# The RWKV stage written out: norm, transposes and projections of batch b+3 beside the recurrence of batch b

## The chip, the core and the metric

The kernel runs on one core of a Trainium2 chip (trn2). The core has a matrix engine (TensorE, PE in the profile; PEld are its weight loads), VectorE (DVE), ScalarE (ACT), GpSimd (POOL) and SyncE (SP), which here only issues transfers. Each engine works through its own instructions in the order in which they were written, and waits on semaphores for the others. The metric is the device time of one execution in microseconds (us).

## What is computed

Eight batches of 512 tokens with 128 channels go through four stages: attention, a mixture of eight experts, an RWKV stage, and the experts again. Each stage adds its result to the running x. The change lies in the third, whose reference is, cut to what matters:

```python
x = x + rwkv(layernorm(x))
# rwkv(x): xx is x moved on by one token
k = einsum('btc,dc->btd', x * mix_k + xx * (1 - mix_k), Wk)   # v, r alike
kc = exp(minimum(k, 60)).transpose(0, 2, 1)
kv = kc * v.transpose(0, 2, 1)
# dconv: weights exp(time_decay) ** distance for older tokens, exp(time_first) for the own one
wkv, wk = dconv(kv), dconv(kc) + 1e-8
out = sigmoid(r) * (wkv / wk).transpose(0, 2, 1)
return einsum('btc,dc->btd', out, Wo)
```

The kernel takes the convolution as a recurrence over the tokens (a scan with a decay `lam` per channel), and the sigmoid as 1 / (1 + exp(-r)), whose denominator is multiplied into that of the division.

## The kernel before

X holds all tokens in SBUF: 32 tiles of 128 tokens by 128 channels, four to a batch. `build_rwkv` is the stage; before it comes `build_experts`, behind it the second `build_route`, with a barrier of all engines on both sides. Inside the stage each engine has its own program.

**Lead-in.** SP loads the experts' results `yg` in four pieces of eight tiles and then, on the same queue, nine weight tensors (`w_in`). GpSimd adds `yg` to X (L1267) and works out the inverse deviations (`norm_scale`, L780 and L781). VectorE takes the statistics (L66, L69) and writes the normalised tokens `xn` (L770), a quarter of the tokens at a time (`normalise_tokens`). PE transposes them into PSUM (L1354), ScalarE copies them to `xT` (L1320). Only after all 32 tiles does VectorE prepare the weights (L1396 to L1404), and only after all eight copies does PE start the projections.

**Recurrence.** `batches` calls a `body` once a batch on each engine: two batches at the front, a loop over pairs, two at the end. PE makes k, v and r of batch b+2 in the PSUM buffer `ps[:, b % 2]`, two matmuls each (current and previous token, L1362 and L1363), and after them the output product of batch b (L1375). VectorE makes `kv` (L1425), the scans `sk` and `sv` (L1426, L1428), the reciprocal of the batch before (L1413), the clamp of the next k, `kmin` (L1408), and the residual add of the batch two back (L1418). ScalarE makes `kc` = exp (L1327), `fkc` (L1331), exp(-r) in `er` (L1333), `er1` (L1335) and `fkv` (L1339). GpSimd makes `dn` (L1289), adds the epsilon (L1291), multiplies by `er1` to `dr` (L1296), makes `num` (L1303) and the output `o` of the batch before (L1278).

**What waits for what.** `kv(b)` needs `kc(b)` and v; `kc(b)` needs the clamp; `dn` needs `fkc` and `sk`; the reciprocal needs `dr`; `o` needs the reciprocal and `num`; the output product needs `o`. All buffers of the recurrence are double, by b % 2.

Of the kernel before, what the change touches and what calls it, by code (L numbers as in the profile page):

```python
# [4 lines left out]
F32 = mybir.dt.float32  # L5
# [7 lines left out]
P = 128  # L13
B = 8
# [1177 lines left out]
def build_rwkv(nc, X, yg, y_dram, xn, ident, mv, rstd, stats, half, time_decay, time_first, mix_k, mix_v, mix_r,  # L1192
# [4 lines left out]
    def batches(engine, body):  # L1197

        for u in range(2):
            body(u, 0, u, True, False)  # L1200
        with engine.Fori(1, B // 2 - 1) as i:
            for u in range(2):
                body(i * 2 + u, i, u, False, False)
        for u in range(2):
            body(B - 2 + u, B // 2 - 1, u, False, True)

    with ExitStack() as ctx:
# [14 lines left out]
        ops = ctx.enter_context(nc.psum_tensor("rwkv_out", [P, 2, T], F32))  # L1222
# [15 lines left out]
        got = [sem(f"gathered{q}") for q in range(LN)]  # L1238
# [4 lines left out]
        pch, vch, ach, lam_s = (sem(n) for n in ("pool_steps", "dve_steps", "act_steps", "lam_ready"))  # L1243

        pool_go = sem("pool_goes")
        block = ctx.enter_context(nc.Block())

        @block.sync
        def _(sp):
            for q in range(LN):  # L1250
                sp.dma_start(yg[:, LNT * q:LNT * q + LNT, :],
                             y_dram[LNT * P * q:LNT * P * (q + 1), :].rearrange("(t p) d -> p t d", p=P)).then_inc(got[q], 16)
            for k, w in enumerate((Wk_b, Wv_b, Wr_b, Wo_b)):
                sp.dma_start(wraw[:, k, :], w).then_inc(w_in, 16)
# [205 lines left out]
```

## Time and profile before

| | us |
|---|---|
| median of 3 runs (lowest to highest) | 995.96 (995.39 to 998.67) |
| the profiled execution, its own time | 996.77 |
| its span, first to last instruction | 995.0 |
| RWKV stage: lead-in, 648.88 to the first `kv` | 33.4 |
| RWKV stage: first to eighth `kv` | 58.0 |
| RWKV stage: eighth `kv` to the last residual add | 15.8 |

The profile has one execution. Its timelines name, for each instruction or merged run of them, the start from the span's first instruction, the time to its end, the engine, the line of the kernel, the operation, what it writes and reads, and in brackets how long the engine was idle before and what ended that. An instruction can start before the one in front of it on its engine has ended, so the distance from start to start is what a further instruction costs. PEclk is the granted TensorE clock as a share of full speed.

### The profile page before, as it was taken

The page shows a single profiled execution, that of the slowest core. Times are in us where ns is not written, and L with a number is a line of the kernel's source. Part 1 is how long each engine was busy: PE and PEld are TensorE (multiplying, and loading weights), DVE is VectorE, ACT ScalarE, POOL GpSimd, SP SyncE. Part 2 cuts the span into 40 slices and gives each one's busy share as a digit, 9 for nine tenths or more (in the row PEclk, how much of TensorE's full clock was granted, in tenths as well). Part 3 has the DMA queues.
Part 4 walks back from the last instruction along what each step waited for, and adds up shares of the span by engine and source line. Part 5 has one row for each costly group of instructions (what it writes and reads, how often), then busy time and mean ns, then how long its engine had stood idle before and what let it go on. Part 6 is the DMA issues. An engine that isn't in the chain of part 4 may idle for free. (4 is left out here: it accounts for less than half of the span.)

```text
span 995.0 us, 22412 instructions
## 1 busy us (share of the span) xinstructions
PE 745.6 (75%) x8403; PEld 442.8 (45%) x8404; DVE 484.3 (49%) x1070; ACT 389.7 (39%) x537; POOL 428.9 (43%) x711
## 2 busy tenths in 40 slices
PE   4088888888998899773699899528764549999980
PEld 2034444545454555562355555314434525555550
DVE  6864454445445344177333333267898553332321
ACT  2047676666767577510222223113330112222220
POOL 3753324242424243230355555364895024555540
PEclk9579999999999899955799999958895559999995
DMA  5884444443434310075011111130000321111116
GB/s 138 166 177 135 97 114 100 116 132 66 133 70 128 82 22 7 3 255 85 17 33 35 33 35 35 24 95 1 0 0 1 57 42 28 33 35 35 35 30 172
DMA packets 66176, 69.69 MB, mean 70 GB/s; under 512 B 11488, under 2 KB 60256, under 8 KB 63776
## 3 DMA queue, kind: packets, MB, share of 16 engines
q1 hardware_dynamic: 61088, 58.07, 24.1%
q0 software_dynamic: 4992, 10.27, 4.3%
q8 instruction: 68, 1.11, 0.5%
q14 instruction: 28, 0.23, 0.1%
HBM read 37.61 MB, written 30.70 MB: 69 GB/s over the span
## 5 line engine op out<-in xcount | busy, mean ns | idle before, releaser
L397 POOL TENSOR_SCALAR_AFFINE_SELECT prob<-prob 128x256 f32<-128x256 f32 x256 | 103.7, 420 | 216.5 <-ACT prob L449 214.6
L449 ACT ACTIVATE prob<-scores 128x768 f32<-128x768 f32 (+1 forms) x192 | 164.6, 884 | 74.5 <-PE scores L590 73.7
L639 PE MATMUL acc<-prob,vpad 128*32 128x64 f32 (+4 forms) x3072 | 131.1, 300 | 11.5 <-issue 10.3
L1099 DVE TENSOR_TENSOR ffn_hg<-ffn_up,ffn_sa 128x512 f32<-128x512 f32 x78 | 53.9, 691 | 175.8 <-PE ffn_up L1146 175.8
L1082 ACT ACTIVATE ffn_sa<-ffn_up 128x512 f32<-128x512 f32 x78 | 46.6, 597 | 226.0 <-PE ffn_up L1136 226.0
L1064 POOL DMA_INDIRECT y_dram<-ffn_yo,ffn_index x78 | 76.8, 985 | 92.3 <-DVE ffn_yo L1109 75.6
L560 DVE TENSOR_REDUCE mx<-scores 128x8 f32<-128x1024 f32 x64 | 77.9, 1223 | 65.4 <-PE scores L620 64.8
L1049 POOL DMA_INDIRECT ffn_xt<-ffn_xn_dram,ffn_index x78 | 77.3, 991 | 62.3 <-POOL ffn_index L1047 61.2
L1136 PE MATMUL ffn_up<-w1s,ffn_xTs 128*128 x156 | 89.3, 655 | 14.6 <-DVE ffn_xTs L1104 6.0
L590 PE MATMUL scores<-qs,k2s 48*128 48x256 bf16 (+3 forms) x512 | 69.2, 311 | 28.8 <-DMA ks<-parts_dram 22.6
L1159 PE MATMUL ffn_y_ps<-w2s,ffn_hgT 128*128 x624 | 87.5, 283 | 3.3 <-issue 0.5
L1159 PEld LDWEIGHTS ffn_y_ps<-w2s,ffn_hgT 128*128 128x128 f32 x624 | 75.8, 191 | 22.1 <-issue 22.1
L1146 PE MATMUL ffn_up<-w1s,ffn_xTs 128*128 x156 | 81.4, 604 | 0.0
L453 ACT ACTIVATE prob<-scores 128x1024 f32<-128x1024 f32 x64 | 65.2, 1025 | 29.2 <-PE scores L605 27.2
L639 PEld LDWEIGHTS acc<-prob,vpad 128*32 128x32 f32 x3072 | 57.3, 113 | 40.6 <-issue 30.6
L590 PEld LDWEIGHTS scores<-qs,k2s 48*128 48x128 bf16 x512 | 20.3, 94 | 93.4 <-issue 87.0
L1143 PEld LDWEIGHTS ffn_hid_ps<-ident,ffn_hg 128*128 128x128 f32 x312 | 38.9, 141 | 40.4 <-issue 40.1
L1087 ACT ACTIVATE ffn_hgT<-ffn_hid_ps 128x512 f32<-128x512 f32 x78 | 46.2, 592 | 3.4 <-PE ffn_hid_ps L1143 3.4
L1143 PE MATMUL ffn_hid_ps<-ident,ffn_hg 128*128 128x128 f32 x312 | 46.9, 273 | 0.0
L1047 POOL COPY ffn_index<-tokens 128x2 uint32<-128x2 uint32 (+1 forms) x78 | 15.0, 192 | 73.2 <-SPq L997 72.7
L1109 DVE TENSOR_SCALAR ffn_yo<-ffn_y_ps,ffn_xt 128x128 f32<-128x128 f32 x78 | 27.4, 351 | 33.6 <-PE ffn_y_ps L1159 31.4
L1118 PE MATMUL ffn_xT_ps<-ident,ffn_xt 128*128 128x128 f32 x78 | 22.3, 286 | 20.0 <-DMA ffn_xt<-ffn_xn_dram,ffn_index 20.0
(218 smaller groups left out, 1175.8 us busy)
## 6 DMA issues: line engine op xcount, KB each, us to landing
parts_dram<-parts SPq DMA_DIRECT2D x144, 128.0 KB, 1.9
k2s<-parts_dram SPq DMA_DIRECT2D x16, 384.0 KB, 4.7
qs<-parts_dram SPq DMA_DIRECT2D x16, 384.0 KB, 4.7
ks<-parts_dram SPq DMA_DIRECT2D x16, 384.0 KB, 4.5
ffn_xn_dram<-xn SPq DMA_DIRECT2D x8, 516.0 KB, 9.9
w1s<-in_L_ffn_w_dram SPq DMA_DIRECT2D x8, 512.0 KB, 8.2
yg<-y_dram SPq DMA_DIRECT2D x8, 512.0 KB, 5.5
w2s<-in_L_ffn_w_dram SPq DMA_DIRECT2D x8, 256.0 KB, 8.3
```

The source lines that it names most:

```text
L397: sel = nc.gpsimd.affine_select(out=m, in_=m, compare_op=ALU.is_ge, fill=0.0, base=0, pattern=[[0, 2], [1, P]], channel_multiplier=-1)
L449: nc.scalar.activation(prob[:, n % RP, a, :].rearrange("p (h n) -> p h n", h=2)[:, :, 0:w], ps.rearrange("p (h n) -> p h n", h=2)[:, :, 0: ...
L453: nc.scalar.activation(prob[:, n % RP, a, :], ps, ACT.Exp, scale=float(HD) ** -0.5)\
L560: V.tensor_reduce(mx[:, u, :, n, :], ps.rearrange("p (h w k) -> p h w k", h=2, k=P), AX.X, ALU.max, negate=True).then_inc(maxed, 1)
L590: mm = nc.tensor.matmul(sc[:, slot, at:at + T - P * kc], k2s[u][rows, p, P * kc:P * kc + P], qs[u][rows, p, P * kc:], start=True, stop=True)
L639: mm = nc.tensor.matmul(acc[32 * g:32 * g + 32, j // 2, col:col + width], vpad[u][:, w, 4 * g + j, :], prob[:, n % RP, a, at[hh]:at[hh] + ...
L1049: nc.gpsimd.indirect_dma_start(out=xt[:, u, :], out_offset=None, in_=xn_dram, in_offset=bass.IndirectOffsetOnAxis(ap=index[:, u, 0:1], axi ...
L1064: nc.gpsimd.indirect_dma_start(out=y_dram, out_offset=bass.IndirectOffsetOnAxis(ap=index[:, u, 1:2], axis=0), in_=yo[:, u, :], in_offset=N ...
L1136: nc.tensor.matmul(up[:, u % 2, 0, :], xT[:, u, :], wa, start=True, stop=True).then_inc(a_s, 1)
L1143: tr = nc.tensor.transpose(hid_ps[:, k, :], hg[:, (u - 1) % Q, P * k:P * k + P], ident[:])
L1146: nc.tensor.matmul(up[:, u % 2, 1, :], xT[:, u, :], wg, start=True, stop=True).then_inc(g_s, 1)
L1159: mm = nc.tensor.matmul(y_ps[:, d % 2, 0:P], hgT[:, d % Q, k, :], wd[k], start=k == 0, stop=k == KF - 1)
```

## The change

Nothing outside `build_rwkv` differs. In it:
- `batches` is gone: the eight batches are written out on every engine, and the norm, transposes and projections of later batches stand among the work of the recurrence, the norm LEAD = 3 batches ahead.
- SP loads `yg` in eight pieces, one a batch. The nine weight tensors are issued by ScalarE, and VectorE prepares the weights before the first statistics.
- GpSimd's `scales(b)` makes, beside the inverse deviation, a `shift` = -mean x deviation; ScalarE's `tokens_in(b)` writes `xn` in four activations with scale and bias (VectorE did it before). ScalarE's `turned(b)` copies the transposes.
- `kv` overwrites v in PSUM. `fkv` reads it there and waits for the second scan. The projections into this buffer wait for `kmin`, `er`, `fkv` and `sv`.
- The epsilon is the bias of `fkc`; GpSimd's pass for it is gone.
- PE adds the residual: X goes through the identity into the output's PSUM, the output product is accumulated on it, and ScalarE's `result(b)` copies the sum to X. VectorE's add is gone. The output has one PSUM buffer instead of two, the other is that of the transposes.

The core of the diff, with what the semaphores' waits need:

```diff
-            for q in range(LN):
-                sp.dma_start(yg[:, LNT * q:LNT * q + LNT, :],
...
-            for k, w in enumerate((Wk_b, Wv_b, Wr_b, Wo_b)):
-                sp.dma_start(wraw[:, k, :], w).then_inc(w_in, 16)
...
+            for b in range(B):
+                sp.dma_start(yg[:, tiles(b), :],
+                             y_dram[T * b:T * b + T, :].rearrange("(t p) d -> p t d", p=P)).then_inc(got[b], 16)
...
+            def add_experts(b):
+                pool.wait_ge(got[b], 16)
+                nc.gpsimd.tensor_tensor(X[:, tiles(b), :], X[:, tiles(b), :], yg[:, tiles(b), :], ALU.add).then_inc(x_s, 1)
+            def scales(b):
+                pool.wait_ge(stat_s, b + 1)
+                ch.link(nc.gpsimd.tensor_scalar(rstd[:, tiles(b)], mv[:, tiles(b), 1], EPS_LN, None, ALU.add))
+                ch.link(nc.gpsimd.tensor_tensor(rstd[:, tiles(b)], rstd[:, tiles(b)], half[:, tiles(b)], ALU.pow))
+                ch.link(nc.gpsimd.tensor_tensor(shift[:, tiles(b)], mv[:, tiles(b), 0], rstd[:, tiles(b)], ALU.mult))
+                nc.gpsimd.tensor_scalar(shift[:, tiles(b)], shift[:, tiles(b)], -1.0, None, ALU.mult).then_inc(scale_s, 1)
...
-                ch.link(nc.gpsimd.tensor_scalar(dn[:, u, :], dn[:, u, :], EPS_RWKV, None, ALU.add))
...
+                if b >= 1:
+                    output(b - 1)
+                if b + LEAD + 1 < B:
+                    add_experts(b + LEAD + 1)
+                if b + LEAD < B:
+                    scales(b + LEAD)
...
+            def tokens_in(b):
+                act.wait_ge(scale_s, b + 1)
+                for t in range(TPB * b, TPB * b + TPB):
+                    n = nc.scalar.activation(xn[:, t, 0:P], X[:, t, :], ACT.Identity, scale=rstd[:, t:t + 1],
+                                             bias=shift[:, t:t + 1])
+                n.then_inc(xn_s, 1)
+            def turned(b):
+                act.wait_ge(xtr_s, b + 1)
+                nc.scalar.activation(xT[:, b, 1:], turn_ps[:], ACT.Copy).then_inc(xT_s, 1)
+            def result(b):
+                act.wait_ge(out_s, b + 1)
+                nc.scalar.activation(X[:, tiles(b), :].rearrange("p t d -> p (t d)"), out_ps[:], ACT.Copy).then_inc(add_s, 1)
...
-                act.wait_ge(kv_s, b + 1)
-                if not first:
+                act.wait_ge(sv_s, b + 1)
+                if b >= 2:
                     act.wait_ge(num_s, b - 1)
-                nc.scalar.activation(fkv[:, u, :], kv[:, u, :], ACT.Copy, scale=etf[:]).then_inc(fkv_s, 1)
+                nc.scalar.activation(fkv[:, u, :], ps[:, u, 1, :], ACT.Copy, scale=etf[:]).then_inc(fkv_s, 1)
+                if b + 2 < B:
+                    turned(b + 2)
+                if b + LEAD < B:
+                    tokens_in(b + LEAD)
+                if b >= 2:
+                    result(b - 2)
...
+            def out(b):
+                pe.wait_ge(o_s, b + 1)
+                if b:
+                    pe.wait_ge(add_s, b)
+                nc.tensor.matmul(out_ps[:], ident[:], X[:, tiles(b), :].rearrange("p t d -> p (t d)"), start=True,
+                                 stop=False, skip_group_check=True)
...
             for b in range(B):
+                if b + 2 < B:
+                    turn(b + 2)
+                    for used in (kmin_s, er_s, fkv_s, sv_s):
+                        pe.wait_ge(used, b + 1)
+                        pe.sem_inc(pe_go, 1)
+                    products(b + 2)
+                if b >= 1:
+                    out(b - 1)
+            out(B - 1)
...
+                if b + 1 < B:
+                    clamp(b + 1)
+                if b >= 1:
+                    reciprocal(b - 1)
+                if b + LEAD < B:
+                    statistics(b + LEAD)
+            reciprocal(B - 1)
```

How the instructions stand in a row now, engine by engine. On ScalarE, from the last activation of one batch to the next batch, before (the names are the tiles told of above):

```order
L1339 ACTIVATE rwkv_fkv<-rwkv_kv,rwkv_etf 128x512
L1327 ACTIVATE rwkv_kc<-rwkv_kmin 128x512
L1331 ACTIVATE rwkv_fkc<-rwkv_kc,rwkv_etf 128x512
L1333 ACTIVATE rwkv_er<-rwkv_ps 128x512
L1335 ACTIVATE rwkv_er<-rwkv_er 128x512
```

The same place in the changed kernel, between batches 2 and 3:

```order
L1354 ACTIVATE rwkv_fkv<-rwkv_ps,rwkv_etf 128x512
L1323 ACTIVATE rwkv_xT<-rwkv_turn 128x512
L1317 ACTIVATE xn<-X,rwkv_shift,rstd 128x128 x4
L1327 ACTIVATE X<-rwkv_out 128x512
L1342 ACTIVATE rwkv_kc<-rwkv_kmin 128x512
L1346 ACTIVATE rwkv_fkc<-rwkv_kc,rwkv_eps,rwkv_etf 128x512
L1348 ACTIVATE rwkv_er<-rwkv_ps 128x512
```

Six activations have come between the last of one batch and `kc` of the next. On GpSimd, one batch of the recurrence before:

```order
L1289 TENSOR_TENSOR rwkv_dn<-rwkv_fkc,rwkv_sk 128x512
L1291 TENSOR_SCALAR rwkv_dn<-rwkv_dn 128x512
L1296 TENSOR_TENSOR rwkv_dr<-rwkv_dn,rwkv_er 128x512
L1303 TENSOR_TENSOR rwkv_num<-rwkv_fkv,rwkv_sv 128x512
L1278 TENSOR_TENSOR rwkv_o<-rwkv_num,rwkv_rd 128x512
```

And a batch from 1 to 3 in the changed kernel:

```order
L1282 TENSOR_TENSOR rwkv_dn<-rwkv_fkc,rwkv_sk 128x512
L1286 TENSOR_TENSOR rwkv_dr<-rwkv_dn,rwkv_er 128x512
L1291 TENSOR_TENSOR rwkv_num<-rwkv_fkv,rwkv_sv 128x512
L1272 TENSOR_TENSOR rwkv_o<-rwkv_num,rwkv_rd 128x512
L1256 TENSOR_TENSOR X<-X,yg 128x512
L1261 TENSOR_SCALAR rstd<-mv 128x4
L1262 TENSOR_TENSOR rstd<-rstd,half 128x4
L1263 TENSOR_TENSOR rwkv_shift<-mv,rstd 128x4
L1264 TENSOR_SCALAR rwkv_shift<-rwkv_shift 128x4
```

The epsilon pass is gone, and the experts' add and the four small instructions of `scales` have come behind the output. On VectorE, one batch before and, under it, a batch from 1 to 4 in the changed kernel:

```order
L1425 TENSOR_TENSOR rwkv_kv<-rwkv_ps,rwkv_kc 128x512
L1426 SCALAR_TENSOR_TENSOR rwkv_sk<-rwkv_lamw,rwkv_kc 128x512
L1428 SCALAR_TENSOR_TENSOR rwkv_sv<-rwkv_lamw,rwkv_kv 128x512
L1413 RECIPROCAL rwkv_rd<-rwkv_dr 128x512
L1408 TENSOR_SCALAR rwkv_kmin<-rwkv_ps 128x512
L1418 TENSOR_TENSOR X<-rwkv_out,X 128x512
```

```order
L1461 TENSOR_TENSOR rwkv_ps<-rwkv_ps,rwkv_kc 128x512
L1462 SCALAR_TENSOR_TENSOR rwkv_sk<-rwkv_lamw,rwkv_kc 128x512
L1464 SCALAR_TENSOR_TENSOR rwkv_sv<-rwkv_lamw,rwkv_ps 128x512
L1429 TENSOR_SCALAR rwkv_kmin<-rwkv_ps 128x512
L1436 RECIPROCAL rwkv_rd<-rwkv_dr 128x512
L1421 BN_STATS stats<-X 128x6 x4
L1424 BN_AGGR mv<-stats 128x2 x4
```

The clamp stands ahead of the reciprocal now, the statistics of batch b+3 stand last, and the residual add is gone.

## Rows read from the trace of the kernel before

**Rows 1.** Timeline of VectorE: one period of the recurrence, and the last add.
```profile
731.82 0.69 DVE L1425 TENSOR_TENSOR rwkv_kv<-rwkv_ps,rwkv_kc 128x512 f32<-128x512 f32 x1 [0.16 <-issue]
732.43 2.25 DVE L1426 TENSOR_TENSOR_SCAN rwkv_sk<-rwkv_lamw,rwkv_kc 128x512 f32<-128x512 f32 x1
734.60 1.19 DVE L1428 TENSOR_TENSOR_SCAN rwkv_sv<-rwkv_lamw,rwkv_kv 128x512 f32<-128x512 f32 x1
735.72 3.32 DVE L1413 RECIPROCAL rwkv_rd<-rwkv_dr 128x512 f32<-128x512 f32 x1
738.96 0.62 DVE L1408 TENSOR_SCALAR rwkv_kmin<-rwkv_ps 128x512 f32<-128x512 f32 x1
739.50 0.67 DVE L1418 TENSOR_TENSOR X<-rwkv_out,X 128x512 f32<-128x512 f32 x1
740.33 0.69 DVE L1425 TENSOR_TENSOR rwkv_kv<-rwkv_ps,rwkv_kc 128x512 f32<-128x512 f32 x1 [0.16 <-issue]
...
755.46 0.69 DVE L1418 TENSOR_TENSOR X<-rwkv_out,X 128x512 f32<-128x512 f32 x1 [1.83 <-PE rwkv_out L1375]
```

**Rows 2.** Timeline of all engines in the lead-in.
```profile
648.88 3.89 SPq L1251 DMA_DIRECT2D yg<-y_dram  x4
...
653.00 4.63 POOL L1267 TENSOR_TENSOR X<-X,yg 128x1024 f32<-128x1024 f32 x2 [13.06 <-DMA yg<-y_dram]
...
655.37 1.65 DVE L66 BATCH_NORM_STATS2 stats<-X 128x6 f32<-128x128 f32 x8 [5.73 <-POOL X L1267]
...
657.05 0.64 DVE L69 BATCH_NORM_AGGREGATE mv<-stats 128x2 f32<-128x6 f32 x8
...
657.91 0.43 SPq L1258 DMA_DIRECT2D rwkv_tf<-L_attn_b_time_first_dram  x1
...
660.36 1.12 PE L1347 MATMUL rwkv_ps<-ident,rwkv_wraw 128*128 128x128 f32 x4 [22.68 <-DMA rwkv_tf<-L_attn_b_time_first_dram]
...
674.65 0.17 DVE L1396 TENSOR_SCALAR rwkv_old<-rwkv_mix 128x3 f32<-128x3 f32 x1
...
676.76 0.48 DVE L1404 TENSOR_SCALAR rwkv_lamw<-rwkv_onew,rwkv_lam 128x512 f32<-128x512 f32 x1
...
676.90 2.07 PE L1362 MATMUL rwkv_ps<-rwkv_xT,rwkv_wcur 128*128 128x512 f32 x2 [0.99 <-DVE rwkv_wold L1401]
...
682.32 0.69 DVE L1425 TENSOR_TENSOR rwkv_kv<-rwkv_ps,rwkv_kc 128x512 f32<-128x512 f32 x1 [1.02 <-PE rwkv_ps L1363]
```

**Rows 3.** Timeline of GpSimd in the same period of the recurrence.
```profile
734.85 2.01 POOL L1289 TENSOR_TENSOR rwkv_dn<-rwkv_fkc,rwkv_sk 128x512 f32<-128x512 f32 x1 [1.25 <-DVE rwkv_sk L1426]
...
738.75 1.27 POOL L1296 TENSOR_TENSOR rwkv_dr<-rwkv_dn,rwkv_er 128x512 f32<-128x512 f32 x1 [0.21 <-POOL rwkv_dn L1291]
```

**Rows 4.** Timeline of GpSimd in the attention stage: first and last of four.
```profile
10.36 0.23 POOL L344 TENSOR_SCALAR t<-mv 128x4 f32<-128x4 f32 x1
...
12.06 0.20 POOL L347 TENSOR_TENSOR t<-t,mv 128x4 f32<-128x4 f32 x1
```

**Rows 5.** Timeline of ScalarE in the last batch of the recurrence.
```profile
739.61 0.63 ACT L1327 ACTIVATE rwkv_kc<-rwkv_kmin 128x512 f32<-128x512 f32 x1 [5.14 <-DVE rwkv_kmin L1408]
740.28 0.72 ACT L1331 ACTIVATE rwkv_fkc<-rwkv_kc,rwkv_etf 128x512 f32<-128x512 f32 x1
740.91 0.58 ACT L1333 ACTIVATE rwkv_er<-rwkv_ps 128x512 f32<-128x512 f32 x1
```

**Rows 6.** Groups by line and form: count, busy us, mean ns, idle before.
```profile
L414 ACT ACTIVATE wkpT<-scores 128x128 f32<-128x128 f32 x1 | 0.3, 277 | 6.4 <-PE scores L668 6.4
```

**Rows 7.** Timeline of PE: first and last of six projections, and two output products.
```profile
717.53 1.02 PE L1362 MATMUL rwkv_ps<-rwkv_xT,rwkv_wcur 128*128 x2
...
721.83 1.02 PE L1363 MATMUL rwkv_ps<-rwkv_xT,rwkv_wold 128*128 x2
...
743.44 1.16 PE L1375 MATMUL rwkv_out<-rwkv_wT,rwkv_o 128*128 128x128 f32 x8 [3.40 <-POOL rwkv_o L1278]
...
750.83 2.08 PE L1375 MATMUL rwkv_out<-rwkv_wT,rwkv_o 128*128 128x128 f32 x8 [6.23 <-POOL rwkv_o L1278]
```

More of the change, by code:

```diff
@@ L1193, in build_rwkv @@
                Wk_b, Wv_b, Wr_b, Wo_b):
[L1197 to L1205, printed above, removed]
+    LEAD = 3
     with ExitStack() as ctx:
@@ L1284, in body, with output @@
+            def output(b):
+                pool.wait_ge(rd_s, b + 1)
+                pool.wait_ge(num_s, b + 1)
+                if b >= 2:
+                    pool.wait_ge(out_s, b - 1)
+                nc.gpsimd.tensor_tensor(o[:, b % 2, :], num[:, b % 2, :], rd[:, b % 2, :], ALU.mult).then_inc(o_s, 1)
+            add_experts(0)
+            for b in range(LEAD):
+                add_experts(b + 1)
+                scales(b)
+            for b in range(B):
+                u = b % 2
                 pool.wait_ge(fkc_s, b + 1)
@@ L1388, in _, with statistics, clamp, reciprocal @@
             ch = Chain(dve, vch)
+            def statistics(b):
+                dve.wait_ge(x_s, b + 1)
+                for t in range(TPB * b, TPB * b + TPB):
+                    st = V.bn_stats(stats[:, t, :], X[:, t, :])
+                ch.link(st)
+                for t in range(TPB * b, TPB * b + TPB):
+                    last = V.bn_aggr(mv[:, t, :], stats[:, t, :])
+                last.then_inc(stat_s, 1)
+            def clamp(b):
+                dve.wait_ge(k_s, b + 1)
+                V.tensor_scalar(kmin[:, b % 2, :], ps[:, b % 2, 0, :], K_CLAMP, None, ALU.min).then_inc(kmin_s, 1)
+            def reciprocal(b):
+                dve.wait_ge(dr_s, b + 1)
+                if b >= 2:
+                    dve.wait_ge(o_s, b - 1)
+                V.reciprocal(rd[:, b % 2, :], dr[:, b % 2, :]).then_inc(rd_s, 1)
             V.memset(xT[:, :, 0], 0.0)
@@ L1404, in _ @@
             ch.link(V.tensor_scalar(lamw[:], onew[:], lam[:], None, ALU.mult))
-            def clamp(b, u):
-                dve.wait_ge(k_s, b + 1)
-                V.tensor_scalar(kmin[:, u, :], ps[:, u, 0, :], K_CLAMP, None, ALU.min).then_inc(kmin_s, 1)
-            def reciprocal(b, u):
-                dve.wait_ge(dr_s, b + 1)
-                V.reciprocal(rd[:, u, :], dr[:, u, :]).then_inc(rd_s, 1)
-            def add_out(b, u):
-                dve.wait_ge(out_s, b + 1)
-                x = X[:, bass.ds(b * TPB, TPB), :].rearrange("p t d -> p (t d)")
-                V.tensor_tensor(x, ops[:, u, :], x, ALU.add).then_inc(add_s, 1)
-            def body(b, k, u, first, last):
-                if not first:
+            for b in range(LEAD):
+                statistics(b)
+            clamp(0)
+            for b in range(B):
+                u = b % 2
+                if b >= 2:
                     dve.wait_ge(num_s, b - 1)
```

153 lines of the change are left out of this document (61 added, 92 removed).

## The prediction, made before the changed kernel ran

> **What bounds the kernel now.** I read the timeline of VectorE in the stage first, then that of all engines at its start, then GpSimd, ScalarE and TensorE. Nothing outside the RWKV stage is touched, and the stage ends in a barrier of all engines, so only its length counts. It has three stretches. The recurrence runs from the first `kv` at 682.32 [rows 2] to the eighth at 740.33 [rows 1], 58.01 us, and is bound by VectorE, whose instructions follow each other almost without a gap. The tail runs from there to the last residual add, 755.46 + 0.69 = 756.15 [rows 1], 15.8 us. The lead-in lasts from 648.88 to the first `kv` [rows 2]: experts' results are added, all 32 tiles are normalised and transposed, and the weights, which arrive last on SP's queue, are worked on after that.
>
> One period of the recurrence on VectorE is 740.33 - 731.82 = 8.51 us [rows 1]: `kv` 0.61, two scans, reciprocal 3.24, clamp 0.54, residual add 0.83, each from start to start. A scan costs 1.12 alone; the other takes 2.17, because GpSimd's elementwise work runs at the same time. Period by period, `kc` of the next batch is ready as soon as VectorE wants it.
>
> **The lead-in.** Now VectorE first waits for the weights, which go out on ScalarE's queue from the stage's start. Nine issues at the 0.43 us of SP's rows end at 652.8, and the last small one lands 2.4 us after its issue (657.91 to 660.36) [rows 2]: 655.2. I take 656.0, since the eight loads of `yg` go out at the same time; the late bound is today's 660.4. From there: PE's four transposes 1.1 and VectorE's weight work 674.65 to 677.24 = 2.6 [rows 2], so the first statistics start at 659.7. Half a row of statistics (1.65 + 0.64 for eight tiles [rows 2]) is 1.15 for a batch. GpSimd then needs 1.9 for one `scales` (next part), 1.16 for the experts' add of a third batch (4.63 for two pieces of 1024 columns [rows 2], so a quarter), 1.9 for the second `scales`; ScalarE 1.6 for the second batch's `tokens_in`, which stands ahead of the first transposed copy, and 0.6 for that copy; PE 1.1 for the second transpose. That is 659.7 + 1.15 + 1.9 + 1.16 + 1.9 + 1.6 + 0.6 + 1.1 = 669.1, and with some 0.4 of hand-overs 669.5. The first `kv` follows the first projection by 682.32 - 676.90 = 5.4 [rows 2], or up to 1.5 more if the clock rises later; I take 675.5, **6.8 us earlier** than now (bounds 7.6 and 2.3).
>
> **The recurrence.** Here the order decides. On ScalarE `kc(b+1)` now stands behind `turned(b+2)`, `tokens_in(b+3)` and `result(b-2)`. `tokens_in(b+3)` waits for `scales(b+3)`, GpSimd's last work of batch b; that waits for `statistics(b+3)`, VectorE's last work of batch b. VectorE's next instruction is `kv(b+1)`, which needs `kc(b+1)`. So for b = 0 to 4 no engine can run ahead: a ring VectorE, GpSimd, ScalarE, VectorE closes once a batch. From the start of `kv(b)`:
> - VectorE: 0.61 + 1.12 + 1.12 + 0.54 to the reciprocal's start, 3.32 for it: 6.7 [rows 1]. Both scans are taken at the free price, since GpSimd starts `dn` only 0.17 after the first scan (734.68 to 734.85 [rows 1, 3]); this `dn` takes 2.0 and is hidden.
> - GpSimd: `output(b-1)` starts 0.17 later and takes 1.27, as `dr` of the same shape does [rows 3], `add_experts(b+4)` 1.16: 9.3. The statistics, 1.15 on VectorE, are over by then. `scales` has four instructions on 128x4; four of that shape run from 10.36 to 12.26 [rows 4]: 1.9, so 11.2.
> - ScalarE: `tokens_in` is four activations on 128x128 with two pointer operands. One without them takes 0.277 [rows 6]; one pointer adds 0.72 - 0.63 = 0.09, and following ones overlap by 0.09 (740.28 to 740.91 for 0.72) [rows 5]. So 3 x 0.37 + 0.46 = 1.56; the bounds are 0.84 (pointers free) and 1.84 (no overlap). Then `result` 0.58 (an activation from PSUM) and `kc` 0.63 [rows 5], less one overlap, and about 0.15 for hand-overs: the next `kv` starts at **14.0**.
>
> The Trainium skill, ScalarE: Activation LUTs, section "What ACT_TABLE_LOAD costs", gives a fixed 186 ns, 93 ns for each pointer operand and 0.833 ns an element, with 93 ns of overlap. By it `tokens_in` would be an estimated 1.64, and the sum 0.4 us longer.
>
> By batches: b = 2 and 3 take 14.0. b = 1 has no `result`: 13.4. b = 4 has no expert add: 12.8. b = 0 has no reciprocal and no output; there GpSimd sets the pace: `dn` from 2.0, 2.2 with its link, `dr` and `num` 2.5 together, add 1.16, `scales` 1.9, then 1.56 and 0.6: 11.9. b = 5 and 6 have no normalisation left, so VectorE's own work is the period: 6.6, and once 1.05 more for a scan beside `output`: 14.3 together. Sum 11.9 + 13.4 + 28.0 + 12.8 + 14.3 = 80.4 against 58.0 now: **22.4 us longer**. Bounds: 18.8 with the pointers free (five times 0.72 less), 25 with no overlap and every scan doubled at b = 5 and 6.
>
> What is taken off costs or gives nothing there: the residual add (0.83) leaves VectorE, the epsilon pass leaves GpSimd, but for b = 0 to 4 VectorE then waits some 6 us a batch, from the end of the statistics at 7.9 to 14.0. `kv` into PSUM keeps the 0.69 of today (it already reads PSUM), between nothing and 0.1 more. `fkv` waits for the second scan instead of `kv`, about 1 us later; GpSimd wants it only at 5.2. PE's work for a batch at the faster clock, six projections 5.3 (717.53 to 722.85 [rows 7]), the transposes 1.1, X through the identity 0.9 (a sixth of that) and four output matmuls 1.2, is 8.5 of the 14.0 and hidden. One PSUM buffer now holds the output, so `out(b-1)` waits for `result(b-2)`; that ends 1.4 into the next batch, and its copy is wanted much later.
>
> **The tail.** Two reciprocals follow each other without an add between (0.8 less); X through the identity adds 0.9 to 1.9 behind the last `o`, and the last output waits for the copy of the one before, up to 1.5 more if PE is at the lower clock (2.08 for what takes 1.16, after 6.23 of idle against 3.40 [rows 7]). Between -1 and +2; I take **+0.5**, as PE's gap there is some 5 us.
>
> **Sum.** The profiled execution took 996.77; 996.77 - 6.8 + 22.4 + 0.5 = 1012.9. It lies 0.8 above the median of the three runs (995.96), so the forecast against that median is 1012.
>
> **Rivals.**
> 1. *PE stays at the lower clock.* What takes 1.16 then takes 2.08 [rows 7], 1.8 times as long: projections 9.5, X 1.6, outputs 2.1, and with the transposes 1.1 (they are at that price in the lead-in) and the copy between, 0.6, a chain of 14.9, above 14.0; with a full doubling 15.9. Four and a half batches at 0.9 to 1.9 are +4 to +8.5, so up to 1020. Against it: PE's gaps in the period above are under 4 us, and after 3.40 of idle it was still fast [rows 7]. 0.06.
> 2. *The weights land no earlier.* Then they are there at 660.4 instead of 656.0, `kv(0)` is at 679.9 and the time 1016.5. For it: in the trace PE waited 22.68 for the last of them [rows 2], which came behind all of `yg`. The Trainium skill, DMA: Bandwidth & Descriptors, section "Issuing engines are not separate DMA queues", says that transfers from all engines interleave on the same 16 DMA engines and another issuer only saves issue time; by that rule this rival is right as far as bytes limit. Against it: SP's later issues were held up (the weights went out only after 652.8), and the last landed 2.4 after its own issue [rows 2]. 0.12.
> 3. *The ring does not close, and the kernel is faster.* If the norm of b+3 were ready three batches ahead, `kc(b+1)` would never wait, and VectorE's own sum would be the period: 6.6 + 1.15 + 1.05 = 8.8 for b = 1 to 4, 5.6 for b = 0, 14.3 for the last two, 55 in all; 996 - 6.8 - 3 + 0.5 = 987. It decides at 1.15 us: GpSimd's and ScalarE's work behind the reciprocal would have to fit beside the statistics, and it is 7.3. 0.06.
> 4. *It comes out level*, if the recurrence grew by 6.3 instead of 22.4. No row speaks for it. 0.03.
>
> **Chances and range.** The forecast has 0.73. About 0.3% is what a measurement of this kernel can tell from no change. Slower by more: forecast and rivals 1 and 2, 0.91; within: 0.03; faster: 0.06. Low ends together (7.6 earlier, 18.8, -1) give 1006, the high ones (2.3, 25, +2) 1021. They hardly meet, so the range is 1005 to 1020, which takes in rival 2 and rival 1 and leaves out some 0.15.
>
> **What would show it.** In the profile after: `kv` of the first batch 26 to 27 us after the stage's start; `kv` to `kv` near 14 for b = 1 to 4 and 7 to 8 for b = 5 and 6; VectorE idle about 6 us a batch ahead of `kv`, put down to ScalarE's `kc`; ScalarE idle ahead of `xn` put down to GpSimd's `shift`. If instead `kv` follows the statistics at once, the ring is wrong and rival 3 is the case; if `turned` waits for PE, rival 1 is.

## The result and the profile after

The changed kernel takes 1014.39 us (median of 4 runs, 1012.29 to 1015.58), the kernel before 997.32 (the three runs above and one more, 995.39 to 1003.74): a ratio of 1.0171, with a 95% interval from 1.0135 to 1.0207. The profiled execution took 1015.58 us, its span 1013.8. From its timeline, against [rows 1, 2]:

| RWKV stage, us | before | after | predicted |
|---|---|---|---|
| lead-in, stage start to the first `kv` | 33.4 | 29.3 | 26.6 |
| recurrence, first to eighth `kv` | 58.0 | 80.3 | 80.4 |
| tail, eighth `kv` to the end of the last write of X | 15.8 | 17.2 | 16.3 |
| sum | 107.3 | 126.8 | 123.3 |

The stage is 19.6 longer and the span 18.8; the rest of the program, which nothing changes, came out 0.8 shorter.

**The recurrence.** The timeline of VectorE, GpSimd and ScalarE in batch 3 of the changed kernel, one turn of the ring; it answers to [rows 1, 3, 5]:

```profile
717.66 0.70 DVE L1461 TENSOR_TENSOR rwkv_ps<-rwkv_ps,rwkv_kc 128x512 f32<-128x512 f32 x1 [6.24 <-issue]
...
721.09 3.34 DVE L1436 RECIPROCAL rwkv_rd<-rwkv_dr 128x512 f32<-128x512 f32 x1
...
724.51 1.27 POOL L1272 TENSOR_TENSOR rwkv_o<-rwkv_num,rwkv_rd 128x512 f32<-128x512 f32 x1 [1.40 <-DVE rwkv_rd L1436]
...
725.20 0.38 DVE L1424 BATCH_NORM_AGGREGATE mv<-stats 128x2 f32<-128x6 f32 x4
...
725.74 1.26 POOL L1256 TENSOR_TENSOR X<-X,yg 128x512 f32<-128x512 f32 x1
...
...
728.79 0.24 POOL L1264 TENSOR_SCALAR rwkv_shift<-rwkv_shift 128x4 f32<-128x4 f32 x1
729.07 1.65 ACT L1317 ACTIVATE xn<-X,rwkv_shift,rstd 128x128 f32<-128x128 f32 x4 [7.16 <-POOL rwkv_shift L1264]
730.62 0.57 ACT L1327 ACTIVATE X<-rwkv_out 128x512 f32<-128x512 f32 x1
731.10 0.62 ACT L1342 ACTIVATE rwkv_kc<-rwkv_kmin 128x512 f32<-128x512 f32 x1
...
731.81 0.70 DVE L1461 TENSOR_TENSOR rwkv_ps<-rwkv_ps,rwkv_kc 128x512 f32<-128x512 f32 x1 [6.23 <-issue]
```

Counted from the start of the `kv` on top, as in the prediction: the reciprocal ends at 6.8 (predicted 6.7), the add of the experts' results at 9.3 (9.3), `scales` at 11.4 (11.2), the next `kv` starts at 14.15 (14.0). VectorE has nothing to do from 725.58 to 731.81; its bracket says 6.23 and no more than "issue", but ahead of the second `kv` of the run the same wait, 6.07, bears the name of `kc`:

```profile
689.83 0.70 DVE L1461 TENSOR_TENSOR rwkv_ps<-rwkv_ps,rwkv_kc 128x512 f32<-128x512 f32 x1 [6.07 <-ACT rwkv_kc L1342]
```

The seven periods are 11.32, 13.67, 14.16, 14.15, 12.93, 6.69 and 7.39, where 11.9, 13.4, 14.0, 14.0, 12.8 and 14.3 for the last two together were predicted.

**The lead-in**, all engines, against [rows 2]:

```profile
649.18 5.71 SPq L1246 DMA_DIRECT2D yg<-y_dram  x8
...
652.41 2.54 POOL L1256 TENSOR_TENSOR X<-X,yg 128x512 f32<-128x512 f32 x2 [3.13 <-DMA yg<-y_dram]
...
653.48 0.45 ACTq L1308 DMA_DIRECT2D rwkv_tf<-L_attn_b_time_first_dram  x1
...
659.48 0.17 DVE L1443 TENSOR_SCALAR rwkv_old<-rwkv_mix 128x3 f32<-128x3 f32 x1 [9.55 <-DMA rwkv_tf<-L_attn_b_time_first_dram]
...
664.52 0.24 POOL L1261 TENSOR_SCALAR rstd<-mv 128x4 f32<-128x4 f32 x1 [9.58 <-DVE mv L1424]
...
666.55 1.65 ACT L1317 ACTIVATE xn<-X,rwkv_shift,rstd 128x128 f32<-128x128 f32 x4 [6.54 <-POOL rwkv_shift L1264]
...
678.51 0.70 DVE L1461 TENSOR_TENSOR rwkv_ps<-rwkv_ps,rwkv_kc 128x512 f32<-128x512 f32 x1 [1.19 <-PE rwkv_ps L1380]
```

The results of the first two batches are added by 654.95, and then GpSimd waits 9.58 for statistics that stand behind the weights on VectorE. The last of the weights was issued at 653.48, soon enough, yet VectorE could read it only at 659.48, 10.3 after the stage's start.

**The tail**, GpSimd, PE and ScalarE, against the last row of [rows 1]:

```profile
767.06 2.07 PE L1386 MATMUL rwkv_out<-X,ident 128*128 128x512 f32 x2 [2.99 <-POOL rwkv_o L1272]
...
768.93 1.92 PE L1389 MATMUL rwkv_out<-rwkv_wT,rwkv_o 128*128 128x128 f32 x8
...
768.96 1.27 POOL L1272 TENSOR_TENSOR rwkv_o<-rwkv_num,rwkv_rd 128x512 f32<-128x512 f32 x1 [1.95 <-DVE rwkv_rd L1436]
770.88 0.60 ACT L1327 ACTIVATE X<-rwkv_out 128x512 f32<-128x512 f32 x1 [6.18 <-PE rwkv_out L1389]
...
771.62 2.05 PE L1386 MATMUL rwkv_out<-X,ident 128*128 128x512 f32 x2 [0.78 <-ACT X L1327]
...
773.46 1.92 PE L1389 MATMUL rwkv_out<-rwkv_wT,rwkv_o 128*128 128x128 f32 x8
...
775.41 0.60 ACT L1327 ACTIVATE X<-rwkv_out 128x512 f32<-128x512 f32 x1 [3.94 <-PE rwkv_out L1389]
```

The last `o` is ready at 770.23. Behind it come the copy of the batch before, X through the identity, the output product and a copy: 5.8 us, of which PE's two steps take 3.8, from 771.62 to the copy at 775.41, at the lower clock (granted 0.50 there).

### The profile page after: what moved, and what is told of

Same layout as the page of the kernel before. It is cut to its first block and busy times, and to the rows that moved or that the text cites. A ratio compares the mean times of both kernels' runs of the same rounds, so it can differ in the third digit from the quotient of the medians.

```text
span 1013.8 us, 22409 instructions
## 1 busy us (share of the span) xinstructions
PE 757.8 (75%) x8419; PEld 447.7 (44%) x8420; DVE 464.4 (46%) x1030; ACT 407.0 (40%) x577; POOL 414.2 (41%) x732
## 3 DMA queue, kind: packets, MB, share of 16 engines
q8 instruction: 69, 1.13, 0.5%
## 5 line engine op out<-in xcount | busy, mean ns | idle before, releaser
L639 PE MATMUL acc<-prob,vpad 128*32 128x64 f32 (+4 forms) x3072 | 128.8, 296 | 11.2 <-issue 9.8
L590 PE MATMUL scores<-qs,k2s 48*128 48x256 bf16 (+3 forms) x512 | 68.7, 307 | 30.4 <-DMA ks<-parts_dram 22.8
L1136 PEld LDWEIGHTS ffn_up<-w1s,ffn_xTs 128*128 128x128 f32 x156 | 23.8, 192 | 30.2 <-issue 28.6
```

Of the source, the lines that this page charges most:

```text
L590: mm = nc.tensor.matmul(sc[:, slot, at:at + T - P * kc], k2s[u][rows, p, P * kc:P * kc + P], qs[u][rows, p, P * kc:], start=True, stop=True)
L639: mm = nc.tensor.matmul(acc[32 * g:32 * g + 32, j // 2, col:col + width], vpad[u][:, w, 4 * g + j, :], prob[:, n % RP, a, at[hh]:at[hh] + ...
L1136: nc.tensor.matmul(up[:, u % 2, 0, :], xT[:, u, :], wa, start=True, stop=True).then_inc(a_s, 1)
```

## The experiments

My theory: the order closes a ring VectorE, GpSimd, ScalarE, VectorE once a batch, and its length is the period. The rival: the engines simply have more work a batch (a load theory), and any order would be slow. For the lead-in the question was whether order or the weights' arrival counts. The stage's three stretches in each kernel, from its profiled execution, and the ratio to the kernel before:

| kernel | lead-in | recurrence | tail | stage | ratio (95% interval) |
|---|---|---|---|---|---|
| before | 33.4 | 58.0 | 15.8 | 107.3 | 1 |
| after | 29.3 | 80.3 | 17.2 | 126.8 | 1.0171 (1.0135 to 1.0207) |
| `ring_open` | 28.9 | 58.3 | 14.6 | 101.8 | 0.9949 (0.9912 to 0.9986) |
| `ring_short` | 30.0 | 65.7 | 15.0 | 110.7 | 1.0041 (1.0024 to 1.0058) |
| `tokens_twice` | 29.1 | 89.2 | 14.5 | 132.8 | 1.0243 (1.0203 to 1.0283) |
| `residual_dve` | 30.4 | 79.4 | 14.3 | 124.1 | 1.0151 (1.0112 to 1.0190) |
| `tail_ahead` | 29.3 | 80.4 | 14.3 | 123.9 | 1.0150 (1.0113 to 1.0187) |
| `lead_in` | 20.7 | 80.6 | 16.9 | 118.2 | 1.0087 (1.0058 to 1.0116) |
| `weights_first` | 27.1 | 80.5 | 17.0 | 124.6 | 1.0162 (1.0131 to 1.0192) |
| `loads_held` | 25.3 | 80.3 | 17.1 | 122.7 | 1.0126 (1.0085 to 1.0166) |
| `open_lead_tail` | 20.2 | 58.3 | 13.1 | 91.6 | 0.9805 (0.9769 to 0.9841) |
| `open_lead_tail_held` | 20.6 | 58.3 | 13.3 | 92.2 | 0.9836 (0.9802 to 0.9870) |

The stage starts between 640.8 and 651.3 us in these traces, though no kernel differs from another ahead of it. So a step of 3 us is read from the stage's stretches, and the ratios say whether it adds up. The kernel before, run beside them, took 992.31 us (beside `ring_open`, `ring_short`, `lead_in` and `weights_first`), 993.12 (beside `tokens_twice`, `residual_dve`, `tail_ahead` and `open_lead_tail`) and 990.64 (beside `loads_held` and `open_lead_tail_held`); the changed kernel was not run again there. The ratios are not the quotients of the two medians, and differ from them by up to 0.0023.

**The ring opened** (`ring_open`). The norm of a batch moves behind the fourth activation of the next batch; all engines do the same work.

```diff
                 nc.scalar.activation(er1[:, u, :], er[:, u, :], ACT.Copy, bias=1.0).then_inc(er1_s, 1)
+                if b >= 1 and b - 1 + LEAD < B:
+                    tokens_in(b - 1 + LEAD)
...
-                if b + LEAD < B:
-                    tokens_in(b + LEAD)
```

> One edit to the changed kernel: on ScalarE the norm of batch b+3 moves from ahead of the next batch's first exponential to behind that batch's fourth activation (er1). Same instructions, same work on every engine. Ring theory (VectorE's statistics, GpSimd's scales, ScalarE's norm and VectorE's next product close a ring once a batch): with the ring open, product to product falls from 13.7 to 14.2 us for batches 1 to 4 to about 9 (VectorE's own 6.6, statistics 1.15, some 1 of slowed scans), batch 0 from 11.3 to about 8.5 (the second projection's transposes still stand ahead); 21 us less than the changed kernel, ratio to the kernel before about 0.995 to 1.0. Load theory (GpSimd's adds, scales and ScalarE's norm are simply more work than the recurrence has room for): the work is the same, the period stays near 14 and the ratio near 1.017.

The recurrence falls from 80.3 to 58.3, the time to 988.2 us (992.31 for the kernel before). The order alone had made the recurrence long. VectorE and GpSimd in two of its periods:

```profile
692.85 0.67 DVE L1461 TENSOR_TENSOR rwkv_ps<-rwkv_ps,rwkv_kc 128x512 f32<-128x512 f32 x1
...
693.09 1.27 POOL L1256 TENSOR_TENSOR X<-X,yg 128x512 f32<-128x512 f32 x1
...
693.43 2.02 DVE L1462 TENSOR_TENSOR_SCAN rwkv_sk<-rwkv_lamw,rwkv_kc 128x512 f32<-128x512 f32 x1
...
694.45 1.02 POOL L1261 TENSOR_SCALAR rstd<-mv 128x4 f32<-128x4 f32 x1
...
701.46 0.67 DVE L1461 TENSOR_TENSOR rwkv_ps<-rwkv_ps,rwkv_kc 128x512 f32<-128x512 f32 x1
...
702.04 1.30 DVE L1462 TENSOR_TENSOR_SCAN rwkv_sk<-rwkv_lamw,rwkv_kc 128x512 f32<-128x512 f32 x1
...
702.20 2.19 POOL L1256 TENSOR_TENSOR X<-X,yg 128x512 f32<-128x512 f32 x1
...
710.56 0.70 DVE L1461 TENSOR_TENSOR rwkv_ps<-rwkv_ps,rwkv_kc 128x512 f32<-128x512 f32 x1 [1.13 <-POOL rwkv_num L1291]
```

The gap ahead of `kv` is gone at 701.46, and at 710.56 it is 1.13 and ends with GpSimd's `num`: by the table of stretches below, VectorE is busy 96% of four periods and GpSimd 88%. In this order the engines' own load sets the pace of these four periods. (The first period, 8.38, is set otherwise: `kc` stands behind `turned`, which waits 3.57 for PE's transposes.)

Batches 1 to 4, after and opened; columns: us, then busy us and instructions of PE, PEld, DVE, ACT, POOL, PEclk, DMA share, GB/s.

```profile
689.83:744.74 54.91, 36.62 (x100) 18.41 (x99) 31.52 (x53) 22.77 (x44) 29.87 (x35) 0.88 0.00 0
```

```profile
685.01:719.43 34.42, 30.01 (x97) 15.16 (x96) 33.15 (x52) 22.60 (x44) 30.29 (x34) 1.00 0.00 0
```

**The ring shortened** (`ring_short`). ScalarE's order stays; VectorE takes the statistics ahead of the reciprocal, and GpSimd makes `scales` ahead of `output` and `add_experts`.

```diff
+                if b + LEAD < B:
+                    statistics(b + LEAD)
                 if b >= 1:
                     reciprocal(b - 1)
-                if b + LEAD < B:
-                    statistics(b + LEAD)
...
+                if b + LEAD < B:
+                    scales(b + LEAD)
                 if b >= 1:
                     output(b - 1)
```

> Order alone again, on the other two engines: VectorE takes the statistics of batch b+3 ahead of the reciprocal, GpSimd makes the scales ahead of the output and of the experts' add. The ring stays closed but loses the reciprocal (3.3), the output and the add, and keeps the wait for GpSimd's numerator: ring theory says about 10.5 a batch for b = 1 to 4 instead of 12.9 to 14.2 and 1.3 less for b = 0, some 14 us less in all, ratio about 1.003. Load theory: no change, 1.017.

Periods 10.09, 9.78, 10.62, 10.26 and 10.62: the ring is shorter by what no longer stands in it, and still closed, since VectorE waits 2.31 for `kc`, which stands behind the norm:

```profile
719.28 1.65 ACT L1317 ACTIVATE xn<-X,rwkv_shift,rstd 128x128 f32<-128x128 f32 x4 [3.38 <-POOL rwkv_shift L1264]
...
721.32 0.62 ACT L1342 ACTIVATE rwkv_kc<-rwkv_kmin 128x512 f32<-128x512 f32 x1
...
722.02 0.70 DVE L1461 TENSOR_TENSOR rwkv_ps<-rwkv_ps,rwkv_kc 128x512 f32<-128x512 f32 x1 [2.31 <-ACT rwkv_kc L1342]
```

**A step of the ring doubled** (`tokens_twice`).

```diff
                 for t in range(TPB * b, TPB * b + TPB):
+                    if b >= LEAD:
+                        nc.scalar.activation(yg[:, t, :], X[:, t, :], ACT.Identity, scale=rstd[:, t:t + 1],
+                                             bias=shift[:, t:t + 1])
                     n = nc.scalar.activation(xn[:, t, 0:P], X[:, t, :], ACT.Identity, scale=rstd[:, t:t + 1],
```

> The four activations of the norm are done a second time for batches 3 to 7, into memory that nobody reads any more, ahead of the real ones; the result is the same. Ring theory: they lie on the ring that closes once a batch, so each of the first five periods grows by 4 x 0.37 = 1.5 us, to 12.8, 15.1, 15.6, 15.6 and 14.4, and the stage by 7.4 us; the ratio to the kernel before goes from 1.017 to about 1.0245. Load theory (VectorE or GpSimd has become slower by its own work): ScalarE is idle for more than half of each period, the added work falls into that, and the periods and the ratio stay as in the changed kernel.

The first five periods are 12.85, 15.21, 15.69, 15.69 and 14.46, each 1.53 or 1.54 longer, 7.7 together, and the ratio is 1.0243. (The seventh is 8.58, 1.2 longer as well: `kc` of the last batch stood behind a `result` that waited 3.04 for PE's output; PE's projections before it had run at the lower clock.) The stage grows by 6.0 and not by 7.7 + 1.2, because its unedited tail came out 2.7 shorter with PE at the faster clock; so the ratio's nearness to 1.0245 is partly luck, and the periods are the proof. ScalarE was idle 7.27 ahead of this work, and still every bit of it is paid:

```profile
713.25 0.49 ACT L1318 ACTIVATE yg<-X,rwkv_shift,rstd 128x128 f32<-128x128 f32 x1 [7.27 <-POOL rwkv_shift L1264]
713.65 0.48 ACT L1320 ACTIVATE xn<-X,rwkv_shift,rstd 128x128 f32<-128x128 f32 x1
...
717.52 0.70 DVE L1464 TENSOR_TENSOR rwkv_ps<-rwkv_ps,rwkv_kc 128x512 f32<-128x512 f32 x1 [7.78 <-issue]
```

**The residual back on VectorE** (`residual_dve`). PE's pass of X and ScalarE's copy go, VectorE adds behind the statistics.

```diff
-                nc.tensor.matmul(out_ps[:], ident[:], X[:, tiles(b), :].rearrange("p t d -> p (t d)"), start=True,
-                                 stop=False, skip_group_check=True)
...
+            def add_out(b):
+                dve.wait_ge(out_s, b + 1)
+                x = X[:, tiles(b), :].rearrange("p t d -> p (t d)")
+                V.tensor_tensor(x, out_ps[:], x, ALU.add).then_inc(add_s, 1)
...
                 if b + LEAD < B:
                     statistics(b + LEAD)
+                if b >= 2:
+                    add_out(b - 2)
```

> The residual goes back to VectorE, behind the statistics of a batch; PE's pass of X through the identity and ScalarE's copy of the result are gone. Ring theory: VectorE has 6 us of idle time a batch there, so the add of 0.8 us costs nothing for batches 2 to 4, and ScalarE's copy (0.55) leaves the ring: -1.6. Periods 5 and 6 are VectorE's own work and get 0.7 longer each: +1.4. In the tail, pass and copy, 2 x 1.9 of PE behind the last two outputs less the add, go: about -3. Sum -3.3, ratio 1.0135 or so. Load theory: each of the adds costs its 0.8 us on VectorE, +5.6, and with the tail the time is 2.5 us longer, ratio 1.0195.

Periods 2, 3 and 4 are 0.5 shorter each (13.68, 13.67, 12.45) with more work on VectorE: an engine that waits in a ring is given work for nothing. The one at b = 5, VectorE's own, is 0.55 longer, the last is level; the tail is 2.9 shorter, its outputs at the lower clock (1.92 to 2.08). Its lead-in was 1.0 longer: the weights landed 10.85 after the start instead of 10.3, and PE's third projection still took 1.64 where it had taken 1.16. The intervals of 1.0151 and 1.0171 overlap, so the time does not tell the two apart; the stretches do.

**X through the identity ahead of the wait** (`tail_ahead`).

```diff
-                pe.wait_ge(o_s, b + 1)
-                if b:
+                out_to = turn_ps if b == B - 1 else out_ps
+                if b and b < B - 1:
                     pe.wait_ge(add_s, b)
...
+                pe.wait_ge(o_s, b + 1)
                 for t in range(TPB):
```

> PE passes X through the identity before it waits for the output of GpSimd, and the last batch uses the PSUM buffer of the transposes, free by then, so that it doesn't wait for the copy of the one before. If the tail's 1.4 us over the kernel before come from the pass (2.05) and that wait (0.8), the end comes some 3 us earlier: the last output matmuls start with the last o at 11.4 us behind the eighth kv instead of 14.6. The recurrence stays as it is, since PE is not on the ring. Ratio 1.014. If PE's clock alone made the tail longer, only the 1.5 us from waiting go.

```profile
763.91 1.92 PE L1387 MATMUL rwkv_turn<-X,ident 128*128 128x512 f32 x2
763.93 1.26 POOL L1272 TENSOR_TENSOR rwkv_o<-rwkv_num,rwkv_rd 128x512 f32<-128x512 f32 x1 [1.95 <-DVE rwkv_rd L1438]
...
765.61 1.92 PE L1391 MATMUL rwkv_turn<-rwkv_wT,rwkv_o 128*128 128x128 f32 x8
767.56 0.60 ACT L1328 ACTIVATE X<-rwkv_turn 128x512 f32<-128x512 f32 x1 [2.82 <-PE rwkv_turn L1391]
```

The last output product starts 11.75 after the eighth `kv` instead of 14.64, and the tail is 14.3 instead of 17.2, at the same lower clock (granted 0.50): X's pass and the wait for the copy had lain on the path. The recurrence is 80.4, as it was. Again the ratio's interval overlaps that of the changed kernel.

**The lead-in reordered** (`lead_in`). The statistics of batches 0 and 1 on VectorE, `tokens_in(0)` on ScalarE and `turn(0)` on PE go ahead of the weights.

```diff
             V.memset(onew[:], 1.0)
+            statistics(0)
+            statistics(1)
             dve.wait_ge(w_in, 16 * 9)
...
             tokens_in(0)
+            act.wait_ge(w_in, 16 * 9)
...
+            turn(0)
             pe.wait_ge(w_in, 16 * 9)
```

> Only the lead-in of the changed kernel is put in another order: VectorE takes the statistics of batches 0 and 1 before it waits for the weights, ScalarE normalises batch 0 before it waits for them, PE transposes batch 0 ahead of the weights. Theory: the late weights (VectorE waited 9.55 us for them) hold up a chain that does not need them; the first product then comes 9 to 10 us earlier, and the recurrence stays as it is: ratio about 1.008. Rival: the experts' results, not the weights, hold the lead-in; then 0 to 3 us.

```profile
645.28 0.87 DVE L1420 BATCH_NORM_STATS2 stats<-X 128x6 f32<-128x128 f32 x4 [3.71 <-POOL X L1256]
...
648.68 1.65 ACT L1312 ACTIVATE xn<-X,rwkv_shift,rstd 128x128 f32<-128x128 f32 x4 [20.50 <-POOL rwkv_shift L1264]
...
651.18 0.17 DVE L1444 TENSOR_SCALAR rwkv_old<-rwkv_mix 128x3 f32<-128x3 f32 x1 [3.39 <-DMA rwkv_tf<-L_attn_b_time_first_dram]
...
661.52 0.70 DVE L1461 TENSOR_TENSOR rwkv_ps<-rwkv_ps,rwkv_kc 128x512 f32<-128x512 f32 x1 [1.95 <-PE rwkv_ps L1379]
```

`xn` of batch 0 is begun 2.5 before the weights are there, and the first `kv` comes 20.7 after the start, 8.6 sooner than in the changed kernel. The recurrence is 80.6, as in the changed kernel.

**The weights' way** (`weights_first`, `loads_held`). First all nine transfers on SP's queue, ahead of `yg`, and none on ScalarE's:

```diff
         def _(sp):
+            for k, w in enumerate((Wk_b, Wv_b, Wr_b, Wo_b)):
+                sp.dma_start(wraw[:, k, :], w).then_inc(w_in, 16)
...
             for b in range(B):
                 sp.dma_start(yg[:, tiles(b), :],
```

> The changed kernel with the nine weight transfers on SP's queue ahead of the experts' results, and none on ScalarE's. It asks why they landed at 659.5 and not at 656: if they shared the transfer engines with the eight pieces, then sent first they land within some 5 us of the stage's start (654), the first pieces come some 3 to 4 us later, and the first product comes about 4 to 5 us earlier, ratio about 1.012. If nine small transfers take 10 us from start to landing whatever else runs, nothing is gained and the pieces' delay is added: ratio 1.017 to 1.021.

The weights were there 6.1 after the start, but the first add began at 7.3 instead of 3.2, and the first `kv` came at 27.1, 2.2 sooner where 4 to 5 had been expected; the ratio can't be told from that of the changed kernel. It mixes two queues and two orders, so the second run leaves the queues as they are and takes away only the company:

```diff
             for b in range(B):
+                if b == 3:
+                    sp.wait_ge(w_in, 16 * 9)
                 sp.dma_start(yg[:, tiles(b), :],
```

> The changed kernel, but SP holds back the experts' results of batches 3 to 7 until all nine weight transfers have landed; the weights stay on ScalarE's queue, and the first two batches' results go out as before. If the weights land late because they share the way with 2 MB of results (rival 2 of the prediction): they land some 6 to 7 us after the stage's start instead of 9.9 to 10.9, GpSimd's first add still starts 3.2 after it, and the first kv comes 3.5 us earlier, at some 25.8 after the start instead of 29.3; ratio 1.0135. If the queue itself is slow with nine issues and small pieces, the landing stays near 10.3 and kv at 29.3; ratio 1.017 or, with the later results, above.

```profile
651.25 0.45 ACTq L1310 DMA_DIRECT2D rwkv_tf<-L_attn_b_time_first_dram  x1
...
654.14 0.17 DVE L1445 TENSOR_SCALAR rwkv_old<-rwkv_mix 128x3 f32<-128x3 f32 x1 [6.13 <-DMA rwkv_tf<-L_attn_b_time_first_dram]
...
672.59 0.70 DVE L1463 TENSOR_TENSOR rwkv_ps<-rwkv_ps,rwkv_kc 128x512 f32<-128x512 f32 x1 [1.09 <-PE rwkv_ps L1382]
```

Issued 4.0 after the stage's start, 647.26, the last small transfer is there at 6.9, and `kv` starts at 25.3, 4.0 sooner. The interval of the ratio overlaps that of the changed kernel, so this too rests on the stretches. The last small transfer's time from issue to landing (columns: transfer, queue, count, KB each, us to landing), after and held:

```profile
rwkv_tf<-L_attn_b_time_first_dram ACTq DMA_DIRECT2D x1, 0.5 KB, 6.0
```

```profile
rwkv_tf<-L_attn_b_time_first_dram ACTq DMA_DIRECT2D x1, 0.5 KB, 2.9
```

**All three orders together** (`open_lead_tail`), and the same with `yg` held (`open_lead_tail_held`); the edits are those above.

> Three orders together: the norm of b+3 behind the next batch's fourth activation, the statistics of the first two batches ahead of the weights, and X through the identity ahead of the wait. If the parts are independent: -26 us from the ring, -8.6 from the lead-in, -3 from the tail, from a ratio of 1.017: 0.979, some 21 us faster than the kernel before. If the earlier lead-in only brings forward work which GpSimd, now nearly full, cannot take up, some of the 8.6 is given back: 0.985.

974.62 us against 993.12 before, ratio 0.9805: the gains add up but for one of them. By itself each order took 25.0 (`ring_open`), 8.6 and 2.9 off the stage, together 36.5; here it is 35.2, since the tail had become shorter in `ring_open` too. The stage is 91.6 long, 15.6 less than before the change: 13.2 of that is the lead-in and 2.7 the tail, while the recurrence takes in the norm of later batches and is as long as it was (58.3 against 58.0). What it would give to take work off VectorE or GpSimd there was not tried.

> The kernel with all three orders, and the results of batches 3 to 7 held back until the weights have landed. There the projections start 9.8 us after the stage's start at the earliest by the first transposed copy, and 9.85 by the weights' work; so an earlier landing is worth 0 to 1.5 us at most, as the copy and the second transpose come next: ratio 0.980, not to be told from the 0.9805 without it. If the landing alone held the lead-in there too, 3.5 us: 0.977. If the held results come too late for the add of the fourth batch, GpSimd, nearly full, gives the same amount back later and the time gets 1 to 3 us longer.

The last weight lands at 6.8 after the start, and the first `kv` is no earlier (20.6 against 20.2), as expected; but the projections begin at 14.5 there, not at the 9.8 of the expectation. The copy of batch 0 begins at 12.9, behind the norm of batch 1:

```profile
657.84 0.25 POOL L1266 TENSOR_SCALAR rwkv_shift<-rwkv_shift 128x4 f32<-128x4 f32 x1
...
658.24 1.63 ACT L1314 ACTIVATE xn<-X,rwkv_shift,rstd 128x128 f32<-128x128 f32 x4
659.78 0.58 ACT L1320 ACTIVATE rwkv_xT<-rwkv_turn 128x512 f32<-128x512 f32 x1
```

Ahead of that norm stand GpSimd's `scales` of batch 1, done at 658.09, and on ScalarE the load of a table (1.28, from 656.51) with three exponentials behind it. Neither comes sooner after the stage's start for weights that land at 6.8 instead of, as in `open_lead_tail`, 10.7.

## Why the prediction was right, and where it missed

- **The recurrence** (+22.4 predicted, +22.3 measured) was right in mechanism, and both waits that the prediction named are in the rows above: VectorE's 6.07 for `kc` and ScalarE's 7.16 for `shift`. That the sums agree to 0.1 is partly luck: batches 1 to 4 came out 0.7 longer together, the first 0.6 and the last two 0.2 shorter. The first was charged 2.2 for `dn`, which took 1.35 from start to start. `ring_open` and `ring_short` change it by order alone, and `tokens_twice` pays every added microsecond on an engine that idles more than half the time. The price of `tokens_in` was 1.56 by rows 5 and 6, 1.65 in the trace: one activation takes 0.48, and the next starts 0.385 later, where 0.46 and 0.37 had been taken. The Trainium skill, ScalarE: Activation LUTs, section "What ACT_TABLE_LOAD costs", led to an estimated 1.64, and the trace agrees with it better.
- **The lead-in** (-6.8 predicted, -4.1 measured) is where a step failed: "I take 656.0, since the eight loads of `yg` go out at the same time". Measured: 659.5. From there on the chain was right, 19.0 to the first `kv` where 19.5 had been summed. The 2.4 us from issue to landing, with 0.8 allowed for the company, came from a transfer that was last on its queue as `yg` was ending; beside 2 MB of `yg` it was 6.0. After the stage's start that is 10.3, where the forecast had 7.1 and rival 2 had 11.5: for this step rival 2 was the better reading, though the total lies between the two. `loads_held` shows the cause, with the same queues and 2.9. The Trainium skill, DMA: Bandwidth & Descriptors, section "Issuing engines are not separate DMA queues", says that another issuer saves issue time and shares the same engines; these runs agree (6.0 beside the bulk, 2.9 with most of it held back), and I had given that rule too little weight (0.12).
- **The tail** (+0.5 predicted, +1.4 measured) was mis-sized. The mechanism was named, but "I take +0.5, as PE's gap there is some 5 us" sits too near the faster clock: all four of PE's steps behind the last two `o` ran at 1.92 to 2.07. With an unedited tail the other kernels gave 14.5 to 17.1, the short ones with PE's last two steps at the faster clock, so the +1.4 holds for the slower case. `tail_ahead` takes 2.9 out of that one.
- **The sum.** 1012 was predicted, 1014.39 measured; 1.0171 of the 995.96 that stood before is 1013.0. The misses of 2.7 and 0.9 make the stage 3.5 longer than forecast, and the rest of the program, 0.8 shorter there, took a little back.
- **Rivals 1 and 3.** PE fell to the lower clock at times in the recurrence (the mean grant is 0.88 there), but its projections for the next batch were done at 727.4 in a period that ended at 731.81, so it was not on the path. Rival 3 gave 987 for a ring that does not close, 9 less than before. The kernel in which it does not takes 988.2, but beside a kernel before at 992.31; its stage is 5.5 shorter, so the nearness of the two times is chance. Its recurrence is 58.3 instead of 55: batches 1 to 4 take 34.4, as rival 3's 35.2 said, but the first takes 8.4 instead of 5.6 and the last two 15.5 instead of 14.3.

## What to carry to other kernels

When work for a later batch is put beside that of this one, look at each engine's queue for the first instruction of the next batch and ask whether what stands ahead of it waits for another engine's last work of this batch: if so, look-ahead in data is none in time, and the period is the length of that ring wherever this is longer than the busiest engine's own work, however idle the engines are. Moving the look-ahead step behind the next batch's first instructions costs one line. And a transfer's time to landing is read beside the transfers that will run with it, since here another queue made the weights' issue earlier, and holding the bulk back shortened their way.

## What the runs showed that I had not expected

- The clash between VectorE and GpSimd has no fixed loser. In the opened ring a scan took 2.02 behind GpSimd's add, which had begun 0.34 before it, and GpSimd's 128x4 instruction then took 1.02 (0.23 elsewhere) behind the scan; 8.6 later the scan took 1.30 and GpSimd's 128x512 add 2.19 (1.26 elsewhere). Each time the one that began later was held.
- One clash went away with the change. Where `dn` began 0.25 to 0.40 into the second scan it took 1.83 to 2.02 before, as in [rows 3]; in the changed kernel it began 0.22 to 0.24 into it and took 1.09 to 1.27 in all eight batches. The scan reads `kv` from PSUM now and from SBUF before. No run moves `kv` alone, so that this is the cause is not shown.

```profile
719.40 1.20 DVE L1464 TENSOR_TENSOR_SCAN rwkv_sv<-rwkv_lamw,rwkv_ps 128x512 f32<-128x512 f32 x1
...
719.63 1.09 POOL L1282 TENSOR_TENSOR rwkv_dn<-rwkv_fkc,rwkv_sk 128x512 f32<-128x512 f32 x1 [4.75 <-ACT rwkv_er L1350]
```

- TensorE's clock differed between kernels. In the changed kernel X's pass took 2.05 after 3.96 of idle (731.35), at the lower of the two levels, where 3.40 of idle in [rows 7] had not cost it; in the opened ring the grant was 1.00 through four batches. In `ring_open` the tail is 2.6 shorter than in the changed kernel though nothing in it was edited: PE's last two steps took 1.10 and 1.05 instead of 2.05 and 1.92, 1.8 of it (granted 1.00 instead of 0.50). The opened ring is not the reason: in `ring_short` and `tokens_twice`, where it is closed, these two steps took 1.10 and 1.05 as well. What raised the clock there stays open.
